# The transposition of the quantized feed-forward values, by one transposing transfer per tile

### What is the reference?

```python
scale = cond @ norm_w.T + 1.0
ms = jnp.mean(x * x, axis=-1, keepdims=True)
h = x * (scale[:, None, :] * jax.lax.rsqrt(ms + EPS))
u = h @ up_w.T                                   # 512 -> 4096
val, gate = jnp.split(u, 2, axis=-1)
h = val * jax.nn.gelu(gate, approximate=False)
hq = h + jax.lax.stop_gradient(act_quant(h) - h) # rounded to whole numbers of -128..127, per row
wq = down_w + jax.lax.stop_gradient(weight_quant(down_w) - down_w)
y = hq @ wq.T                                    # 2048 -> 512
return y + x
```

### What does the change do?

The sixteen transpositions per tile by TensorE, the PSUM bank between, and the two copies by ScalarE go. SyncE issues one transposing transfer from `h_q` to `hq_t` in their place. It waits until `h_q` of the tile is complete and the down product of the tile before has read `hq_t`. In SyncE's program it stands after the loads of `x` and `shift`, ahead of the store of `x1` and of the tile's ring loads. `down` and the next tile's writing of `h_q` wait for the transfer's semaphore.

```diff
+        def transpose_h(p):
+            if p.exists:
+                wait(sp, s["q3"], p, 1, 1)
+                wait(sp, s["y"], p - 1, 1, 1)
+                sp.dma_start_transpose(hq_t[:, :, :], h_q[:, :]).then_inc(s["hqt"], 16)
...
                 sp.dma_start(shift[n.slot(2)][:, :], ...
+            transpose_h(t - 1)
             store(t - 2)
...
-        def hq_out(p, half):
-            if p.exists:
-                wait(act, s["hqt_ps"], p, 2, half + 1)
-                wait(act, s["y"], p - 1, 1, 1)
-                nc.scalar.activation(hq_t[:, half * 8:half * 8 + 8, :].rearrange("p q t -> p (q t)"),
-                                     q_bank[:, :].bitcast(BF16), ACT.Copy).then_inc(s["hqt"], 1)
...
-                wait(dve, s["hqt_ps"], p - 1, 2, 2)
+                wait(dve, s["hqt"], p - 1, 16, 16)
                 nc.vector.tensor_scalar(h_q[:, :], hidden[:, :], MAGIC, 127.0, ALU.subtract, ALU.min)\
...
-        def transpose_h(p, half):
-            if p.exists:
-                wait(pe, s["q3"], p, 1, 1)
-                wait(pe, s["hqt"], p, 2, half)
-                for k in range(8):
-                    f = half * 8 + k
-                    done = nc.tensor.transpose(q_bank[:, :].bitcast(BF16)[:, k * P:(k + 1) * P],
-                                               h_q[:, f * P:(f + 1) * P], g.ident_bf[:, :])
-                done.then_inc(s["hqt_ps"], 1)
...
         def down(p):
             if p.exists:
-                wait(pe, s["hqt"], p, 2, 2)
+                wait(pe, s["hqt"], p, 16, 16)
```

More of the change, by code:

```diff
@@ L233, in phase_a @@
     assert early.at <= lo_at
-    tr_bank, gate_bank, val_bank, q_bank, gen_bank, y_bank = bank[0], bank[1:3], bank[3:5], bank[5], bank[6], bank[7]
+    tr_bank, gate_bank, val_bank, gen_bank, y_bank = bank[0], bank[1:3], bank[3:5], bank[6], bank[7]
     s_w2, s_w2_ready = sem("a_w2"), sem("a_w2_ready")
@@ L247, in phase_a @@
     names = """stats meanvar vareps rstd0 xhat xw x0 ss ms rstd1 xn xn_t h_hi h_lo gate val gelu hid
-        pmax amax clip deq inv scale q1 q2 q3 hqt_ps hqt y x1""".split()
+        pmax amax clip deq inv scale q1 q2 q3 hqt y x1""".split()
     s = {n: sem("a_s_" + n) for n in names}
@@ L407, in body @@
         def body(t):
-            n, p = t + 1, t - 1
+            n = t + 1
             st = stats[n.slot(LOOP)]
@@ L428, in body @@
                     .then_inc(s["xn"], 1)
-            hq_out(p, 0)
             gen_out(t, 1)
             gelu_block(t, 2)
-            hq_out(p, 1)
             if n.exists:
@@ L714, in body @@
             up(t, 1)
-            transpose_h(p, 0)
             generate(t, 1)
             up(t, 2)
-            transpose_h(p, 1)
             if n.exists:
```

### What did one profiled run look like?

How to read it: one execution, slowest core, us unless ns; L and a number is a source line. 1 busy time by engine, 2 the same in 40 slices (tenths; PEclk the granted TensorE clock), 3 DMA queues, 4 the chain that set the end, 5 groups by cost and what they waited for, 6 DMA issues and landing times.

```text
span 2883.0 us, 38814 instructions
## 1 busy us (share of the span) xinstructions
PE 2801.1 (97%) x14448; PEld 2205.7 (77%) x14448; DVE 1162.0 (40%) x1907; ACT 1097.6 (38%) x2043; POOL 579.1 (20%) x574
## 2 busy tenths in 40 slices
PE   4999999999999989999999999999999999999998
PEld 3667677677677768888888887888888888888887
DVE  4643443433434455555555555332222222222222
ACT  3233333333232255555555555433232333232321
POOL 1111111111111232222222221212121212121212
PEclk7999999999999999999999999999999999999999
DMA  6255454554553131111111111411112111212221
GB/s 242 77 143 132 132 143 125 133 141 132 141 134 73 37 120 56 55 55 55 55 55 55 55 55 55 150 62 63 59 59 66 66 52 66 70 63 62 70 78 51
DMA packets 226688, 251.72 MB, mean 87 GB/s; under 512 B 143792, under 2 KB 143792, under 8 KB 224624
## 3 DMA queue, kind: packets, MB, share of 16 engines
q1 hardware_dynamic: 226144, 249.04, 28.5%
q10 hardware_dynamic: 400, 0.72, 0.1%
HBM read 207.57 MB, written 42.14 MB: 87 GB/s over the span
## 4 chain that ended last, share of the span: by engine, by line
PE 81%; DVE 7%; ACT 5%; issue 3%; DMA 2%; POOL 1%; SPq 0%; DVEq 0%; ACTq 0%; POOLq 0%
PE bank L136 23%; PE bank L138 22%; PE bank L137 22%; PE bank L701 4%; DVE b_k_lo L1068 3%; PE bank L1099 3%; PE bank L689 3%; ACT b_k_hi L973 2%; PE bank L1158 1%; PE bank L1137 1%; PE bank L679 1%; PE bank L1173 1%; DVE b_shifted L1021 1%; DVE b_top L1018 1%; ACT b_x_n L960 1%
## 5 line engine op out<-in xcount | busy, mean ns | idle before, releaser
L136 PE MATMUL bank<-a_up_hi,a_h_hi 128*128 128x512 f32 x1024 | 415.2, 405 | 7.7 <-DVE a_h_lo L542 3.7
L136 PE MATMUL bank<-c_u_hi,c_w_hi 128*128 128x512 f32 x1024 | 403.7, 394 | 0.0
L138 PE MATMUL bank<-a_up_hi,a_h_lo 128*128 128x512 f32 x1024 | 402.1, 393 | 0.0
L137 PE MATMUL bank<-a_up_lo,a_h_hi 128*128 128x512 f32 x1024 | 401.5, 392 | 0.0
L138 PE MATMUL bank<-c_u_hi,c_w_lo 128*128 128x512 f32 x1024 | 401.2, 392 | 0.0
L137 PE MATMUL bank<-c_u_lo,c_w_hi 128*128 128x512 f32 x1024 | 401.1, 392 | 0.0
L1499 DVE TENSOR_TENSOR c_prod<-bank,c_prod 128x512 f32<-128x512 f32 x128 | 88.5, 692 | 640.7 <-PE bank L138 640.7
L1384 POOL TENSOR_TENSOR c_d_lo<-c_d_raw,c_d_hi 128x512 fp32r<-128x512 f32 x128 | 164.8, 1288 | 779.9 <-ACT c_d_hi L1425 779.9
L524 DVE TENSOR_TENSOR a_hidden<-bank,a_hidden 128x512 f32<-128x512 f32 x128 | 88.4, 691 | 489.9 <-PE bank L138 489.9
L136 PEld LDWEIGHTS bank<-a_up_hi,a_h_hi 128*128 128x128 f32 x1024 | 193.5, 189 | 88.4 <-issue 42.4
L1422 ACT ACTIVATE c_prod<-bank 128x512 f32<-128x512 f32 x128 | 76.6, 598 | 430.6 <-PE bank L138 429.6
(11 more groups left out here) (193 smaller groups left out, 4833.7 us busy)
## 6 DMA issues: line engine op xcount, KB each, us to landing
a_ring<-in_gen_t SPq DMA_DIRECT2D x128, 512.0 KB, 3.4
c_d_raw<-in_out_t SPq DMA_DIRECT2D x128, 256.0 KB, 2.9
gen_dram<-a_stage SPq DMA_DIRECT2D x128, 128.0 KB, 3.8
a_x<-in_x SPq DMA_DIRECT2D x32, 256.0 KB, 4.1
a_raw_up_raw<-in_up_t SPq DMA_DIRECT2D x4, 2048.0 KB, 20.2
x_dram<-a_x SPq DMA_DIRECT2D x32, 256.0 KB, 4.6
b_first_adapter<-gen_dram SPq DMA_DIRECT2D x16, 512.0 KB, 3.6
b_adapter<-gen_dram SPq DMA_DIRECT2D x16, 512.0 KB, 3.7
```

What stands on the lines that cost most here:

```text
L136: nc.tensor.matmul(out, a[0], b[0], start=first, stop=False)
L137: nc.tensor.matmul(out, a[0], b[1], start=False, stop=False)
L138: return nc.tensor.matmul(out, a[1], b[0], start=False, stop=last)
```

### How fast was the old version?

| what | value |
|---|---|
| median of three runs | 2883.61 us (2883.35 to 2883.79) |
| the profiled execution's own time, and its span | 2884.83 us, 2883.0 us |
| busy in the span: PE, PEld, DVE, ACT, POOL | 97%, 77%, 40%, 38%, 20% |
| stretch 700 to 822 us (four tiles of phase A): PE busy | 122.00 of 122.00 us, granted clock 1.00 |
| stretch 700 to 822 us: busy share of the DMA engines | 0.51, 135 GB/s |
| generator's block `a_ring`, 512 KB: issue to landing | 3.4 us median, 128 times |
| `gen_dram<-a_stage`, 128 KB in pieces of 128 bytes: issue to landing | 3.8 us median, 128 times |
| ScalarE's copies of `q_bank` to `hq_t` | 64 times, 1.02 us each |

### What was predicted before the run?

The prediction took TensorE to bound phase A: 2884 us less 32 us for the transpositions makes 2852 us. With most of that saving kept and a possible small last-tile loss, it forecast 2854 us, range 2845 to 2980 us.

### Faster or slower?

The kernel now needs 0.63% less time.

The kernel after takes 2866.14 us (median of 4 runs, 2864.66 to 2867.28) against 2883.7 us before (4 runs beside it): 17.6 us less, a ratio of 0.9937 with a 95% interval of 0.992 to 0.9954. The profiled execution took 2865.61 us, its span is 2863.8 us; against the profiled execution before that is 19.2 us less in both; the difference to 17.6 us is the spread of single executions.

What follows compares the result with a forecast made beforehand.

Steps and rivals of the forecast that it cites:

- What leaves TensorE leaves the time, 1.0 us per tile: Phase A: TensorE is always busy, so dropping its sixteen transpositions saves 1.0 us per tile, 32 us over 32 tiles.
- The sum: Whole kernel: 2884 us before, less 32 us for TensorE's transpositions in 32 tiles, makes 2852 us.
- ScalarE's copies count for nothing: Phase A: ScalarE's two copies per tile, 1.02 us each, save no time because ScalarE mostly waited for TensorE.
- The transfer takes 5 to 9 us: Each phase A tile: expected duration of the added 512 KB transposing transfer, which the trace did not contain.
- two bounds far apart, 3.4 and 15 us: Transfer duration: a plain 512 KB transfer lands in 3.4 us; four 128 KB stores in small pieces, one after another, about 15.
- About 9 us can be added to the queue before TensorE stalls: SyncE's queue in phase A: room before the first ring load behind the transfer comes too late for its product.
- The feared case: Transfer holds SyncE's queue about 20 us; 26 tiles stall some 11 us each, about 3138 us; chance of slower 0.37.
- Only the last tile, where nothing covers it, may lose a few microseconds: End of phase A: the transfer hides completely at its lower bound, except in the last tile, costing a few microseconds.

### Why was the prediction right in direction, and 12 us too hopeful?

The prediction was 2854 us, by 32 us taken from TensorE less a small loss; 2866.14 us was measured. The kernel is faster by 17.6 us, within the range of 2845 to 2980 us.

Main cause of the measured outcome: past the start-up TensorE was busy without a gap in phase A (810 of 810 us from 120 to 930 us), and each tile lost its sixteen transpositions, 0.95 us from one down product to the next (30.47 to 29.52 us), 30.8 us up to the last tile's quantized values; then the last tile gave 11.1 us back, most of it because its transposing transfer met phase B's loads in flight and landed after 13.8 us, with nothing for TensorE to do. With the last tile alone put back on TensorE and ScalarE the kernel took 2857.96 us, 26.6 us less than the kernel before beside it.

- "What leaves TensorE leaves the time, 1.0 us per tile": right. The sum counted 32 tiles, and 31 earn it: the last tile's transposition lies in the stretch after them, which got longer. 31 times 1.0 us is 31 us, and 30.8 us were measured. That it came so near is in part luck: past the start-up a tile gave 0.96 us, and 3.0 us came from the first two tiles, where TensorE waits for the quantized down weights; of four kernels with the change two began their first down product at 110 us and two at 113 us.
- "ScalarE's copies count for nothing": consistent with the traces. ScalarE's busy time fell by 58.9 us (1097.6 to 1038.7 us), and what was saved is explained without it. In the last tile alone TensorE did wait for the two copies, 1.21 and 1.12 us; there the longer wait for the transfer took their place.
- "The transfer takes 5 to 9 us": right for the 31 that have work over them, 4.3 to 8.5 us to landing, 5.7 us at the median. It was a guess between two bounds far apart, 3.4 and 15 us.
- "About 9 us can be added to the queue before TensorE stalls": right. Issuing holds the queue for 3 to 5 us, and in the tile that was read 4.5 us of room were left. The feared case, 20 us in the queue and a stall in each tile, did not come; TensorE was busy for all of the time from 300 to 900 us.
- "Only the last tile, where nothing covers it, may lose a few microseconds": this is the term that was mis-sized. The step from the sum, 2852 us, to the forecast, 2854 us, left about 2 us for it, and it cost 11.1 us. The place was named, but the price went by transfers from the middle of phase A, where the DMA engines are busy for half of the time (0.51), and left out what they carry at the end of it. The profile before showed it: while TensorE did the last transpositions, the loads of phase B moved 434 GB/s and landed after 10.8 us, at the median of four. With three of those four 1 MB loads issued behind the transfer it landed in 6.5 us and the kernel took 2859.57 us, 25.0 us less than the kernel before beside it. Issued from ScalarE's queue, with the loads left in their order, it landed in 14.3 us and the kernel took 2868.47 us, 16.1 us less. So the loads in flight set the delay, not the order within one queue, and not the transfer's own duration.
- A second part of the 11.1 us was not foreseen at all: after 11.9 us without work TensorE's sixteen down products took 5.97 instead of 3.47 us, at a granted clock of 0.57 instead of 1.00, which is 2.5 us of the 11.1 us. The wait is not shown to be the reason: with the last tile put back on TensorE and ScalarE, after a gap of 1.1 us, they took 5.15 us at 0.67. That cause stays open.

### What carries over to other kernels?

Here work taken from an engine that was busy without a gap came back nearly in full, 0.95 of 1.0 us per tile, where a transfer took its place and had other work over it; count only the tiles that are so covered. For the last tile of a phase, price the transfer with the loads that are in flight at that moment, here the next phase's first loads, and not with a DMA that is half idle: either keep that one tile on the compute engines, which was worth 9.0 us here, or let the later loads go behind it, which was worth 7.4 us. Another queue was no way around loads that already filled the engines.

### What did the runs show of the hardware that was not expected?

- The transposing transfer of 512 KB goes in about 2,080 packets of some 256 bytes and at best landed in 4.3 us, at the median in 5.7 us; a plain load of the same size took 3.5 us in the same kernel. The Trainium skill ("Advanced Engine Details and Errata", section "X-Bar Transpose (TRN2)") calls transposing transfers as fast as regular ones. In this kernel they were slower, 5.7 against 3.5 us. They also read from another place than the plain loads, the core's own memory in place of the chip's main memory, and no run here parts the two.
- With the last transfer issued from ScalarE's queue, it moved 1 packet in its first 4.2 us, beside 419 of the loads. From 993 to 997 us, beside loads in packets of some 7 KB on average, it got about the same number of packets but a far smaller share of bytes: 217 packets against 222, with 0.06 against 1.60 MB.
- The issue itself took longer while the loads were in flight: 11.78 us on SyncE and 10.37 us on ScalarE, against 3.75 us at the median. On ScalarE that also kept its next instruction waiting: its input was ready at 990.98 us, and it began at 999.18 us.
